# First weight gathers of the sorted experts: from one block between two rounds of scatters to places inside and behind the second round

## The chip, the cores and the metric

The kernel runs on one core of one Trainium2 chip. Its time is the device time of that core in microseconds; the median of three runs of the kernel before is 1017.87 us (1017.54 to 1018.94).

## The reference, cut to what matters

The input `x` is 16 sequences of 128 tokens with 256 features. Two layers follow each other, each with cross-attention and a mixture of experts:

```python
x = x + _L0_xattn_ref(_layernorm(x), ctx_1024, ctx_1024, ...)
x = x + _L0_ffn_ref(_layernorm(x), ...)      # 8 experts, 2 per token, 1 shared expert
x = x + _L1_xattn_ref(_layernorm(x), ctx_1024, ...)
x = x + _L1_ffn_ref(_layernorm(x), ...)      # 16 experts, 4 per token, shared experts
```

The change lies in the first layer's experts, `_L0_ffn_ref`:

```python
h = jnp.einsum('bsd,edh->bseh', x, W1) * jax.nn.silu(jnp.einsum('bsd,edh->bseh', x, W3))
expert_out = jnp.einsum('bseh,ehd->bsed', h, W2)
out = jnp.einsum('bsed,bse->bsd', expert_out, w_full)     # w_full: zero but for 2 experts
hs = jnp.einsum('bsd,dh->bsh', x, Ws1) * jax.nn.silu(jnp.einsum('bsd,dh->bsh', x, Ws3))
out = out + jnp.einsum('bsh,hd->bsd', hs, Ws2)            # the shared expert, all tokens
```

## The kernel before, in words

Each of five engines (PE, ACT, DVE, POOL, SP) runs its own written-out list of instructions, and semaphores order them. Nothing is planned at run time: the order in each list is the order in the code.

In the first layer's expert part the router (`route`, on DVE) picks two experts for each of the 2048 tokens and works out at which row of a sorted table, `sorted_x` in device memory, each token's copy belongs. POOL then scatters the normed rows `xn_all` there, in two rounds `r` (first and second expert of a token) of 16 indirect transfers each (`b`, 128 rows of 1032 bytes; L424). Ahead of each round POOL writes that round's gate weight into the rows' last column (L421), and ahead of the second one it waits until all of the first have landed (L420). All transfers count up the semaphore `scatter`.

The sorted table is cut into 23 tiles of 256 rows, each of one expert. A tile's weights come in two halves `h` of 768 KB, each by one indirect gather into a slot of `w_raw` (`tile_weights(j, h)`, L407). For tile 0 the gather waits for nothing, for tile 1 for two splits of the shared expert's weights, for later tiles for the split of the slot's last contents (`w_lo`). Before the tiles, POOL also reads each tile's labels from the loaded rows (`tile_labels`, L433 and L434), which PE awaits ahead of turning the tile's rows (`tile_turn`, L1343).

While POOL scatters, PE, ACT and DVE compute the shared expert for all tokens (`experts`): eight steps, each with two blocks of twelve up products (L1282, `up`), an activation on ACT (L621), a product on DVE (L1022), a split into high and low parts (L626, L1030), and 24 down products (L1318, `down`), which count up the semaphore `y` twice a step, to `STEPS * 2` = 16 in all. DVE adds the results to `xres` (L1009, `acc`). In the seventh and eighth step ACT and DVE also split tile 0's two weight halves into high and low parts (L573, L971). When all eight steps have been added, PE turns tile 0 and the tiles begin. SP loads the sorted rows of tiles 0 and 1 (L345) once all 32 scatters have landed.

The lists of PE, ACT and DVE are unrolled through the shared expert and the first pair of tiles, then run in a loop over pairs of tiles; POOL's list is unrolled throughout this part.

Of the kernel before, what the change touches and what calls it, by code (L numbers as in the profile page):

```python
# [34 lines left out]
def program(nc, x, ctxT, maskrow, tab_in, ident_in, aw, ab, arow, rw, rrow, fw, sort_in, empty_in, sorted_x, summed, out):  # L35
# [7 lines left out]
    with ctx:  # L43
# [136 lines left out]
        def stage_sems(names, l):  # L180
            return {n: sem(f"{n}_{l}") for n in names}
# [7 lines left out]
              for l in range(2)]  # L189
        FF = [stage_sems(["w_in0", "w_in1", "w_hi", "w_lo", "up", "act", "hid", "hhi", "hlo", "y", "acc",  # L190
                          "route"], l) for l in range(2)]
# [45 lines left out]
        STEPS = 2 * NBLK  # L237
# [133 lines left out]
        def _(pool):  # L371
# [21 lines left out]
            def sorting():  # L393

                pool.wait_ge(TS["const_in"], 16 * 5)
               
                nc.gpsimd.tensor_copy(before_bf[:], sort_c[:, 0:P]).then_inc(TS["const"], 1)
                nc.gpsimd.memset(ones_bf[:], 1.0).then_inc(TS["const"], 1)
                pool.wait_ge(TS["idx"], 1)

                def tile_weights(j, h):

                    if j == 1:
                        pool.wait_ge(FF[0]["w_lo"], 2)
                    elif j > 1:
                        pool.wait_ge(TS["w_lo"], 2 * j + h - 3)
                    nc.gpsimd.indirect_dma_start(  # L407
                        out=w_raw4[2 * (j % 2) + h], out_offset=None, in_=fw[0].rearrange("u p c -> (u p) c"),
                        in_offset=bass.IndirectOffsetOnAxis(ap=w_idx[:, h, j:j + 1], axis=0),
                        bounds_check=2 * E0 * P - 1, oob_is_err=True).then_inc(TS[f"w_in{2 * (j % 2) + h}"], 16)  # L410

                pool.wait_ge(LN["ln_xn"], 2 * B)

                nc.gpsimd.tensor_copy(xn_all[:, :, D], sort_c[:, NSORT:NSORT + B]).then_inc(TS["tlabel"], 1)
                for r in range(2):
                    if r:
                        for j in range(2):
                            for h in range(2):
                                tile_weights(j, h)
                        pool.wait_ge(TS["scatter"], 16 * B)  # L420
                    nc.gpsimd.tensor_copy(xn_all[:, :, D + 1], place_w[:, r, :]).then_inc(TS["tlabel"], 1)  # L421
                    pool.wait_ge(TS["tlabel"], r + 2)
                    for b in range(B):
                        nc.gpsimd.indirect_dma_start(  # L424
                            out=sorted_x, out_offset=bass.IndirectOffsetOnAxis(ap=place[:, r, b:b + 1], axis=0),
                            in_=xn_all[:, b, :], in_offset=None,
                            bounds_check=TILES * TILE - 1, oob_is_err=True).then_inc(TS["scatter"], 16)

                def tile_labels(j):

                    number = xs[:, j % 2, :, D]
                    pool.wait_ge(TS[f"x_in{j % 2}"], 16 * (j // 2 + 1))
                    nc.gpsimd.tensor_copy(tile_w[:, j, :], xs[:, j % 2, :, D + 1]).then_inc(TS["tlabel"], 1)  # L433
                    nc.gpsimd.tensor_copy(tile_to[:, j, :], number).then_inc(TS["tlabel"], 1)  # L434

                def tile_sum(j):

                    pool.wait_ge(TS["ycopy"], j + 1)
                    pool.wait_ge(TS["tlabel"], 3 + 2 * j + 2)
                    if j:  # L440
                        pool.wait_ge(TS[f"y_out{(j - 1) % 2}"], 32 * ((j - 1) // 2 + 1))
                    for c in range(2):
                        nc.gpsimd.indirect_dma_start(  # L443
                            out=summed, out_offset=bass.IndirectOffsetOnAxis(ap=tile_to[:, j, c:c + 1], axis=0),
                            in_=y_sb[:, j % 2, c, :], in_offset=None, bounds_check=TOK + TILE, oob_is_err=True,
                            compute_op=ALU.add).then_inc(TS[f"y_out{j % 2}"], 16)

                tile_labels(0)
                for j in range(1, TILES + 3):
                    if j < TILES:  # L450
                        for h in range(2 if j > 1 else 0):
                            tile_weights(j, h)
                        tile_labels(j)
                    if j >= 3:
                        tile_sum(j - 3)
# [10 lines left out]
            for l in range(2):  # L466
# [60 lines left out]
                if l == 0:  # L527
                    sorting()
                    continue
# [1258 lines left out]
```

## Time and profile before

| what | value |
|---|---|
| median of three runs | 1017.87 us |
| the profiled execution's own time | 1023.66 us |
| its span, first to last instruction | 1021.9 us |
| PE busy | 889.0 us (87%) |
| DVE busy | 655.2 us (64%) |
| ACT busy | 479.7 us (47%) |
| POOL busy | 376.4 us (37%) |
| PE in the chain that ended last | 62% |
| POOL's own queue (software_dynamic) | 46.44 MB, 16.5% of 16 engines' span |
| mean granted PE clock | 0.948 |

A profile is of one execution, and all times in it are counted from its first instruction. PE is the matmul engine; busy times overlap between engines, so they don't add up to the span. The chain that ended last is followed back from the last instruction, each step to what released it. An idle time is put down to the engine that released it, to "issue" where no wait shows, to "remote" where a semaphore was awaited that no recorded instruction explains. The granted clock is the share of PE's full clock that the chip allowed.

### The profile page before, as it was taken

What the parts mean: (1) busy time and instruction counts of PE and PEld (TensorE: products, weight loads), DVE (VectorE), ACT (ScalarE), POOL (GpSimd) and SP (SyncE); (2) the same over time, 40 slices, a digit from 0 to 9 for tenths busy, and PEclk for the clock granted to TensorE, in tenths of its full rate; (3) what the DMA queues carried; (4) which work ended last, traced back from release to release, by engine and by line L of the source; (5) the groups of instructions that cost most, each with busy time, mean ns of one, the idle gap of its engine ahead of it and who ended that gap; (6) DMA issues with size and microseconds to landing.
All of it is one profiled execution on the core that took longest, in us unless ns stands there. A gap on an engine that the chain in (4) does not pass through costs nothing.

```text
span 1021.9 us, 20962 instructions
## 1 busy us (share of the span) xinstructions
PE 889.0 (87%) x7941; PEld 772.9 (76%) x7941; DVE 655.2 (64%) x1367; ACT 479.7 (47%) x796; POOL 376.4 (37%) x390
## 2 busy tenths in 40 slices
PE   4588887777498999999965999978899999999997
PEld 3476765566388999999954777756788888888886
DVE  5767674472175777767759455644966666666666
ACT  3455358531135677766634665585222222222222
POOL 3344235027502888888751231130121212121210
PEclk9799899978599999999986899998999999999999
DMA  7019210004314888888652000010001010101002
GB/s 200 21 30 249 89 68 3 1 16 171 124 62 141 239 228 222 236 228 239 186 119 66 13 23 2 33 32 1 16 16 32 15 31 15 31 15 31 15 1 83
DMA packets 46112, 85.43 MB, mean 84 GB/s; under 512 B 6240, under 2 KB 33120, under 8 KB 45920
## 3 DMA queue, kind: packets, MB, share of 16 engines
q0 software_dynamic: 14784, 46.44, 16.5%
q1 hardware_dynamic: 31264, 38.09, 12.6%
q8 instruction: 45, 0.74, 0.3%
q14 instruction: 19, 0.16, 0.1%
HBM read 63.73 MB, written 20.79 MB: 83 GB/s over the span
## 4 chain that ended last, share of the span: by engine, by line
PE 62%; DVE 12%; issue 8%; ACT 7%; POOL 6%; DMA 4%; DVEq 0%; ACTq 0%; POOLq 0%
PE bank L1282 34%; PE bank L1318 12%; DVE low_f L1120 3%; PE bank L1377 3%; PE bank L1451 3%; PE bank L1557 2%; DMA summed<-y_sb,tile_to 2%; POOL summed L443 2%; PE bank L1478 2%; DMA w_raw<-in_fw,w_idx 1%; PE bank L1530 1%; PE bank L1520 1%; DVE xres L1009 1%; DVE qk L1088 1%; ACT prob L672 1%
## 5 line engine op out<-in xcount | busy, mean ns | idle before, releaser
L1022 DVE TENSOR_TENSOR hid<-bank,act_sb 128x512 f32<-128x512 f32 x88 | 60.9, 692 | 139.0 <-ACT act_sb L621 111.1
L1282 PE MATMUL bank<-xT_hi,w_hi 128*128 128x512 f32 x352 | 142.8, 406 | 6.6 <-DVE hid L1022 3.3
L621 ACT ACTIVATE act_sb<-bank 128x512 f32<-128x512 f32 x88 | 52.7, 598 | 200.5 <-PE bank L1282 166.3
L1282 PE MATMUL bank<-xT_lo,w_hi 128*128 128x512 f32 x352 | 141.6, 402 | 1.7 <-issue 1.7
L1282 PE MATMUL bank<-xT_hi,w_lo 128*128 128x512 f32 x352 | 142.1, 404 | 0.8 <-issue 0.8
L1009 DVE SCALAR_TENSOR_TENSOR xres<-bank,gate,xres 128x256 f32<-128x256 f32 x320 | 132.6, 476 | 0.8 <-PE bank L1318 0.8
L382 POOL TENSOR_TENSOR w_hi<-w_raw,zero_col 128x768 fp32r<-128x768 f32 (+1 forms) x20 | 31.9, 1595 | 254.8 <-PE bank L1318 246.8
L1318 PE MATMUL bank<-w_hi,hid_hi 128*128 128x256 f32 x352 | 100.2, 285 | 11.3 <-issue 5.5
L1282 PE MATMUL bank<-xsT_hi,w_hi 128*128 128x256 f32 x368 | 105.9, 288 | 2.3 <-DVE xsT_lo L976 1.5
L443 POOL DMA_INDIRECT summed<-y_sb,tile_to x46 | 95.6, 2079 | 27.7 <-issue 12.0
L1318 PE MATMUL bank<-w_hi,hid_lo 128*128 128x256 f32 x352 | 99.9, 284 | 6.6 <-issue 6.6
L1318 PE MATMUL bank<-w_lo,hid_hi 128*128 128x256 f32 x352 | 99.7, 283 | 4.7 <-issue 4.6
L1282 PE MATMUL bank<-xsT_hi,w_lo 128*128 128x256 f32 x368 | 102.7, 279 | 0.0
L1282 PE MATMUL bank<-xsT_lo,w_hi 128*128 128x256 f32 x368 | 102.6, 279 | 0.0
L1120 DVE TENSOR_REDUCE low_f<-bank 128x4 f32<-128x512 f32 x128 | 79.4, 683 | 32.0 <-PE bank L1457 24.2
L626 ACT ACTIVATE hid_hi<-hid 128x512 fp32r<-128x512 f32 x88 | 55.6, 632 | 91.1 <-PE bank L1318 54.6
L1282 PEld LDWEIGHTS bank<-xT_hi,w_hi 128*128 128x128 f32 x352 | 67.8, 193 | 21.9 <-issue 5.2
L573 ACT ACTIVATE w_hi<-w_raw 128x1536 fp32r<-128x1536 f32 x46 | 68.0, 1481 | 31.3 <-DMA w_raw<-in_fw,w_idx 31.0
L971 DVE TENSOR_TENSOR w_lo<-w_raw,w_hi 128x1536 fp32r<-128x1536 f32 x46 | 80.6, 1752 | 2.1 <-ACT w_hi L573 2.1
L1282 PEld LDWEIGHTS bank<-xT_lo,w_hi 128*128 128x128 f32 x352 | 67.9, 193 | 17.3 <-issue 1.1
L1318 PEld LDWEIGHTS bank<-w_hi,hid_hi 128*128 128x128 f32 x352 | 66.6, 189 | 17.5 <-DVE hid_lo L1030 7.4
L1282 PEld LDWEIGHTS bank<-xT_hi,w_lo 128*128 128x128 f32 x352 | 68.5, 195 | 14.1 <-issue 1.1
(200 smaller groups left out, 2196.5 us busy)
## 6 DMA issues: line engine op xcount, KB each, us to landing
w_raw<-in_fw SPq DMA_DIRECT2D x18, 384.0 KB, 3.0
sorted_x<-empty_row SPq DMA_DIRECT2D x2, 2967.0 KB, 20.4
xs<-sorted_x SPq DMA_DIRECT2D x23, 258.0 KB
ctx_raw<-in_ctxT SPq DMA_DIRECT2D x8, 512.0 KB, 4.4
summed<-empty_row SPq DMA_DIRECT2D x1, 2304.0 KB, 26.9
xres<-in_x SPq DMA_DIRECT2D x4, 512.0 KB, 8.1
xn_all<-summed SPq DMA_DIRECT2D x4, 512.0 KB, 5.6
out_x<-xres SPq DMA_DIRECT2D x4, 512.0 KB, 3.0
```

Source lines behind the costliest of these rows:

```text
L382: nc.gpsimd.tensor_tensor(w_hi[par][:, 0:W], raw, zero_col[:].to_broadcast([P, W]), ALU.subtract).then_inc(f["w_hi"], 1)
L443: nc.gpsimd.indirect_dma_start(out=summed, out_offset=bass.IndirectOffsetOnAxis(ap=tile_to[:, j, c:c + 1], axis=0), in_=y_sb[:, j % 2, c, ...
L573: nc.scalar.activation(w_hi4[s][:], w_raw4[s], ACT.Copy).then_inc(TS["w_hi"], 1)
L621: nc.scalar.activation(act_sb[:, (ls * J + j) % 2, :], bank[2 * ((ls * J + j) % 2) + 1][:], ACT.Silu).then_inc(f["act"], 1)
L626: nc.scalar.activation(hid_hi[:, ls % 2, j, :], hid[:, (ls * J + j) % 2, :], ACT.Copy).then_inc(f["hhi"], 1)
L971: nc.vector.tensor_tensor(w_lo4[s][:], w_raw4[s], w_hi4[s][:].bitcast(F32), ALU.subtract).then_inc(TS["w_lo"], 1)
L1009: nc.vector.scalar_tensor_tensor(out=rows, in0=bank[4 + 2 * (ls % 2) + sub // 2][:, D * (sub % 2):D * (sub % 2 + 1)], scalar=gate[:, ds(it ...
L1022: nc.vector.tensor_tensor(hid[:, r, :], bank[2 * r][:], act_sb[:, r, :], ALU.mult).then_inc(f["hid"], 1)
L1120: nc.vector.tensor_reduce(low_f[:, b % 2, r, :], bank[r][:].rearrange("p (h t) -> p h t", h=GRP), AX.X, ALU.max, negate=True).then_inc(a[" ...
L1282: last = nc.tensor.matmul(dst, lh, rh, start=(i == 0), stop=(i == len(pairs) - 1))
L1318: last = nc.tensor.matmul(dst, h, w, start=(i == 0), stop=(i == len(pairs) - 1))
L1377: last = nc.tensor.matmul(bank[5 + q][:, D * c:D * (c + 1)], left, right, start=(h == 0 and i == 0), stop=(h == 1 and i == len(todo) - 1))
```

## The change

The four gathers of tiles 0 and 1 no longer stand between the two rounds. Tile 0's halves are issued inside the second round, after the scatters with `b` = 3 and `b` = 11. Tile 1's first half is issued behind the last scatter. Then POOL waits until `y` has reached 12 of 16 (six of eight shared steps), and issues tile 1's second half. The labels of tiles 0 and 1 and the gathers of tile 2 come behind it, as in the code that follows.

```diff
                 for r in range(2):
                     if r:
-                        for j in range(2):
-                            for h in range(2):
-                                tile_weights(j, h)
                         pool.wait_ge(TS["scatter"], 16 * B)
                     nc.gpsimd.tensor_copy(xn_all[:, :, D + 1], place_w[:, r, :]).then_inc(TS["tlabel"], 1)
                     pool.wait_ge(TS["tlabel"], r + 2)
...
                             bounds_check=TILES * TILE - 1, oob_is_err=True).then_inc(TS["scatter"], 16)
+                        if r and b in (3, 11):
+                            tile_weights(0, b // 8)
+                tile_weights(1, 0)
+                pool.wait_ge(FF[0]["y"], STEPS * 2 - 4)
+                tile_weights(1, 1)
```

## Rows read from the trace of the kernel before

**Rows 1.** Waits, 205 to 310 us: who waited for whom; us, times, longest.
```profile
ACT act_sb L621 <- remote: 34.2, 2, 23.4
```

**Rows 2.** Chain in order of time: start, us, what, count.
```profile
231.91 5.61 PE bank L1282 x24
...
240.39 5.38 PE bank L1282 x23
...
275.62 7.57 PE bank L1282 x22
283.19 2.87 PE bank L1318 x24
286.06 5.61 PE bank L1282 x24
...
300.14 5.96 PE bank L1318 x48
```

**Rows 3.** Timeline of PE: start, us, engine, line, what, count [idle before <-releaser].
```profile
242.80 0.40 PE L1282 MATMUL bank<-xT_lo,w_hi 128*128 128x512 f32 x1
...
245.94 0.40 PE L1282 MATMUL bank<-xT_lo,w_hi 128*128 128x512 f32 x1 [0.17 <-issue]
246.18 0.28 PE L1318 MATMUL bank<-w_hi,hid_hi 128*128 128x256 f32 x1
...
248.92 0.28 PE L1318 MATMUL bank<-w_hi,hid_hi 128*128 128x256 f32 x1
...
270.72 0.37 PE L1318 MATMUL bank<-w_lo,hid_hi 128*128 128x256 f32 x1 [1.73 <-issue]
...
307.05 0.66 PE L1343 MATMUL bank<-ident,xs 128*128 128x128 f32 x4 [0.97 <-DVE xres L1009]
```

**Rows 4.** Timeline of ACT, 237 to 294 us.
```profile
237.56 0.60 ACT L621 ACTIVATE act_sb<-bank 128x512 f32<-128x512 f32 x1 [0.82 <-PE bank L1282]
...
262.99 0.60 ACT L621 ACTIVATE act_sb<-bank 128x512 f32<-128x512 f32 x1 [23.45 <-remote]
...
275.69 0.60 ACT L621 ACTIVATE act_sb<-bank 128x512 f32<-128x512 f32 x1 [10.71 <-remote]
...
293.60 1.47 ACT L573 ACTIVATE w_hi<-w_raw 128x1536 fp32r<-128x1536 f32 x1
```

**Rows 5.** Timeline of POOL, 223 to 290 us.
```profile
223.51 1.66 POOL L424 DMA_INDIRECT sorted_x<-xn_all,place  x1 [0.99 <-POOL xn_all L421]
...
244.42 0.97 POOL L424 DMA_INDIRECT sorted_x<-xn_all,place  x1 [0.30 <-issue]
245.69 1.05 POOL L407 DMA_INDIRECT w_raw<-in_fw,w_idx  x1 [0.30 <-issue]
...
250.69 0.22 POOL L421 COPY xn_all<-place_w 128x16 f32<-128x16 f32 x1
251.76 1.06 POOL L424 DMA_INDIRECT sorted_x<-xn_all,place  x1 [0.85 <-POOL xn_all L421]
...
271.02 0.97 POOL L424 DMA_INDIRECT sorted_x<-xn_all,place  x1 [0.30 <-issue]
...
277.46 0.19 POOL L434 CAST tile_to<-xs 128x2 int32<-128x2 f32 x1
289.23 1.05 POOL L407 DMA_INDIRECT w_raw<-in_fw,w_idx  x1 [11.59 <-DVE w_lo L971]
```

**Rows 6.** GB/s in 40 slices of 0.125 us; from 225, 245 and 270 us.
```profile
GB/s 0 0 0 0 0 33 429 396 198 0 0 0 0 0 0 0 0 0 0 0 297 396 297 66 0 0 0 0 0 0 231 297 396 132 0 0 0 0 0 0
...
GB/s 66 0 0 0 0 0 0 231 297 396 132 0 0 0 0 0 0 0 0 246 49 0 295 98 0 0 49 49 492 295 393 393 442 295 344 295 344 442 295 492
...
GB/s 429 363 264 0 0 0 0 0 0 0 330 396 297 33 0 0 0 0 0 0 231 363 396 66 0 0 0 0 0 0 0 0 0 0 0 0 0 0 50 173
```

**Rows 7.** Stretches: length, busy us (count) by engine, granted clock, DMA share, GB/s.
```profile
251.00:260.00 9.00, 2.74 (x7) 1.94 (x7) 0.00 (x0) 0.00 (x0) 6.41 (x7) 0.50 0.85 327
260.00:273.00 13.00, 3.41 (x9) 2.39 (x9) 2.08 (x4) 1.23 (x2) 9.25 (x10) 0.50 0.29 105
```

## The prediction

> **What bounds the kernel now.** I read the page's share table and chain first, then the waits, the timeline of each engine and the transfer rates around the changed lines. PE carries 62% of the chain, so what counts is when PE gets through its shared-expert products (the eight steps ahead of the tiles) and starts the tiles. There the list of waits between 205 and 310 us has an odd entry near its head: ACT waited twice, 34.2 us together, for something that is no engine's record [rows 1]. The chain shows the normal beat: a step is 24 up products in 5.61 us and 24 down products in 2.87 us, with a hole from 245.8 to 275.6 [rows 2].
>
> What the hole is: PE's 24 down products from 246.18 to 270.72 come 1.02 us apart [rows 3] where 0.12 is normal [rows 2]. Before that the signals went late. Of the up products that begin at 240.2 the twelfth starts at 242.80 and the last at 245.94 [rows 3]; ACT, which needs only their completion, takes them at 262.99 and 275.69 [rows 4], 19.8 and 29.3 us late. One step earlier ACT started at 237.56 on products that ended at 237.52 [rows 2, 4]. So completions stop reaching the others between 237.5 and 243.2, PE itself crawls from about 245.6, and both come free at 275.6.
>
> Its price: at 246.18 five down and three up blocks are left, 5 x 2.87 + 3 x 5.61 = 31.2 us, which would end at 277.4. They end at 306.1 [rows 2]. The hole costs 28.7 us, and the first tile's turn follows 0.97 us behind the end, at 307.05 [rows 3].
>
> What runs beside it: POOL scatters round one from 223.51 to 245.39, issues four gathers from 245.69, then round two from 251.76 to 271.99 [rows 5]. Scatter bytes flow from 225.6 to 246.4, gather bytes from 247.4, and the last scatter bytes stop at 273.0 [rows 6]. PE is released 2.6 us after that. Between 251 and 260 the DMA engines are 85% busy, between 260 and 273 only 29%, and PE crawls in both [rows 7].
>
> **The change, part by part.** *Four gathers removed from between the rounds.* POOL now has nothing there but the wait for round one. Its bytes stop at 246.4; I take landing at 246.7 (246.4 is the low end; 250.69, when POOL's copy ran without a wait for it, the high end). The first scatter comes 1.1 us behind (0.22 copy and the 0.85 idle shown in its row [rows 5]), at 247.8 instead of 251.76.
>
> *Two gathers set into round two.* A scatter takes (271.02 - 251.76)/15 = 1.28 us, a gather about 1.3 [rows 5]. The last scatter starts at 247.8 + 15 x 1.28 + 2 x 1.3 = 269.6 and ends at 270.6, 1.4 us earlier than now.
>
> *The hole itself.* The price of a pause is not in the trace of before, so I bound it. Release came 2.6 us after the last scatter bytes [rows 2, 6]. In the new order bytes stop at 246.4 and start again 2.1 us after the first scatter's issue (223.51 to 225.6 in round one [rows 5, 6]), at 249.9: a silence of 3.5 us, longer than 2.6. Today that silence lasts 1.0 us, as the gathers fill it. At one end it frees PE at 249.0, at the other it frees nothing and the hole ends 1.4 us earlier with the last scatter. I take the first, since the bytes are the nearest thing to the release in the rows. PE has then started 7 of 24 down products (the seventh at 248.92 [rows 3]); 17 x 0.12 = 2.0 us are left, so they end at 251.0 and not 249.05: 2.0 us lost.
>
> *Round two fills the same path again.* In round one completions went late 12 to 17.6 us after the first bytes, and PE's own pace fell after 20 us. From 249.9 that gives 262 to 267.5 and 269.9. Release is 3.6 us after POOL's last scatter, as now (271.99 to 275.6), at 274.2. PE's crawl of 4.3 us costs about 4 us, and a slow start behind it 2.4 us (22 products took 7.57 us from 275.62, where 22 x 0.234 = 5.15 are normal [rows 2]; the granted clock had been at 0.50, the lower of its two levels, through the crawl [rows 7]). ACT's late signals may stop the next up block a little sooner; with that I take 7 us, between 0 if the path does not fill again and 12 if the signals stop PE from 264 on.
>
> Sum: 28.7 - 2.0 - 7.0 = 19.7 us gained, the shared experts end at 286.4. The profiled execution took 1023.66 us (span 1021.9, 1.76 around it), which gives 1003.96; the median of the timed runs stood 5.79 lower, so 998.2. I forecast 998.
>
> *What the moved work meets then.* Tile 0's second half is gathered after twelve scatters: 247.8 + 12 x 1.28 + 1.3 = 264.5. The first gather's bytes came 1.7 us after its issue at 245.69 [rows 5, 6], and 768 KB at 327 GB/s [rows 7] take 2.4: it lands about 268.6. ACT takes it 12.5 us before the end of the shared products (293.60 against 306.1 [rows 4, 2]), that is at 273.9: covered by 5.3 us. Tile 1's first half goes out at 270.9 and lands about 275. Its second half waits for twelve `y`, the sixth of eight down blocks, which ends at 294.5 now, 11.6 us before the end, then at 274.8. Queued behind that wait on POOL are the labels of tiles 0 and 1 (277.46 was the last now [rows 5]) and the two gathers of tile 2. PE's turn needs tile 0's labels at 287.4, so the wait hides by 10 us; it would cost if the end came within 2 us of the twelfth `y`. The rows of tiles 0 and 1 arrive with the last scatter, 1.4 us earlier than now, about 275: no bound while the products end at 286. SP's queue keeps its order. The tiles themselves have the same instructions, so I carry the gain to the end unchanged.
>
> **A rule that speaks against it.** The trace has PE crawling with the DMA engines 29% busy [rows 7], after the last gather's bytes. The Trainium skill ("DMA: Bandwidth & Descriptors", section "Queues, rings and completion order") says that each DMA engine alternates between its queues packet by packet. By that rule gathers could hold another queue's packet only for a packet's time, their place would not matter, and the time would be that of the first rival below. The rows agree as far as the time from 260 to 273 goes.
>
> **Rivals.**
> 1. *Scatters alone hold the hole, and a short pause does not free it: no change.* For it: the lateness began by 243.2, 2.5 us before the first gather's issue at 245.69; with scatters alone from 260 on nothing got better; the gather of 289.23 disturbs nothing, as blocks keep 5.61 us around it [rows 2]. Also, release came 3.6 us after POOL's last scatter had ended, and POOL's new pause is 245.39 to 247.8, only 2.4. Against: in round one the same scatters ran 12 us and more without harm, so the path empties as well as fills. Time: 1.4 us from the earlier last scatter, 1016.5.
> 2. *Slower: the gathers behind the twelfth `y` bunch.* Tile 1's second half and both of tile 2 now go out in one row on POOL from about 294.9 if the hole stays; before, tile 2's went alone at 289.23 and later. Three times 768 KB at the 327 GB/s of the flood [rows 7] is 7.2 us. If such a flood makes PE crawl, as from 251 to 260, it loses about 6 of these 7 us and 2.4 for the clock: 1016.5 + 8.4 = 1025. It decides if gathers, not scatters, hold PE. Against: the one at 289.23.
> 3. *The hole belongs to profiled executions only.* Then the shared products already end at 277.4 in the timed runs, and tile 0's second half, landing at 268.6 where 264.9 is wanted, comes up to 3.7 us late: about +3, 1021. Against: timed runs are only 5.79 us below the profiled one, not 28.7.
>
> **How the numbers follow.** A difference under 0.2%, 2 us, can't be told from none here (the three runs lie 1.4 us apart). The forecast has 0.50, all of it faster; rival 1 0.30, within 2 us; rival 2 0.12 and rival 3 0.08, both slower. So faster 0.50, same 0.30, slower 0.20. The forecast's own range runs from 28.7 - 4 for the late half tile (993) to 2 + 12 us lost with 3 more for the wait chain (1006). To take in rival 1 and most of rival 3 the range is 991 to 1021; rival 2 and small tails stay out.
>
> **What would show it.** Right: no scatter or gather bytes between 246.4 and about 249.9; ACT's wait without a record ends near 249 and not at 262.99; PE at 0.12 us per down product by 250; a shorter second crawl that ends near 274; the first tile's turn near 287. Rival 1: first turn near 305.6, ACT still starting near 262. Rival 2: wide gaps on PE near 296 to 303. Rival 3: a profile that gains 20 us with timed runs that don't. The forecast is wrong if the crawl goes on past 252, whatever the gathers do.

## The result, and the profile after

The kernel after takes 1001.53 us (median of ten runs, 997.89 to 1012.29), the kernel before 1018.4 us beside it (1017.29 to 1024.22): a ratio of 0.9836, 95% interval 0.9805 to 0.9868. The forecast was 998. The profiled execution took 997.36 us, its span is 995.6 us. In the rows of after every line from the scatters on stands 2 higher than in the kernel before, and 3 lower in POOL's loop of scatters: L421 is the scatter, L418 the label copy, L1284 `up`, L1320 `down`, L623 ACT's activation, L575 and L973 the split of a tile's weights on ACT and DVE.

The spans differ by 26.3 us, in three parts. The first scatter starts at 219.78 and not at 223.51 [rows 5]; those 3.7 us came up before anything that was changed, and differ from execution to execution (219.52 to 226.75 in the profiles below). From the first scatter to the first tile's turn it took 63.0 us where it had been 83.5: 20.5 us, in the changed stage. The rest behind that turn was 2.1 us shorter. The medians differ by 16.9 us only: the profiled execution of before lay 5 us above its median (1023.66 against 1018.4), that of after 4 us below. To compare a time of after with one of before in this stage, add 3.7.

POOL and the second engine of interest, DVE, after (start, length, engine, line, what, idle before and its releaser):

```profile
240.69 0.97 POOL L421 DMA_INDIRECT sorted_x<-xn_all,place  x1 [0.30 <-issue]
243.57 0.21 POOL L418 COPY xn_all<-place_w 128x16 f32<-128x16 f32 x1 [1.91 <-DMA sorted_x<-xn_all,place]
244.59 1.00 POOL L421 DMA_INDIRECT sorted_x<-xn_all,place  x1 [0.81 <-POOL xn_all L418]
...
250.22 1.05 POOL L407 DMA_INDIRECT w_raw<-in_fw,w_idx  x1 [0.30 <-issue]
...
256.96 2.45 POOL L421 DMA_INDIRECT sorted_x<-xn_all,place  x1 [0.30 <-issue]
...
263.63 1.05 POOL L407 DMA_INDIRECT w_raw<-in_fw,w_idx  x1 [0.30 <-issue]
...
268.88 0.98 POOL L421 DMA_INDIRECT sorted_x<-xn_all,place  x1 [0.30 <-issue]
270.17 1.05 POOL L407 DMA_INDIRECT w_raw<-in_fw,w_idx  x1 [0.31 <-issue]
271.53 1.69 POOL L407 DMA_INDIRECT w_raw<-in_fw,w_idx  x1 [0.30 <-issue]
```

```profile
256.81 1.76 DVE L973 TENSOR_TENSOR w_lo<-w_raw,w_hi 128x1536 fp32r<-128x1536 f32 x1 [2.27 <-issue]
```

The transfer rate after, in slices of 0.125 us, from 240, 245 and 256 us:

```profile
GB/s 66 0 0 0 0 0 0 231 297 396 132 0 0 0 0 0 0 33 462 363 198 0 0 0 0 0 0 0 0 0 0 0 0 0 0 0 0 0 0 0
...
GB/s 0 0 0 0 0 0 0 0 0 330 429 264 33 0 0 0 0 0 0 0 0 0 0 297 396 297 66 0 0 0 0 0 0 231 297 429 99 0 0 0
...
GB/s 297 396 132 0 0 0 0 0 0 132 363 363 198 0 0 0 0 0 0 0 0 0 0 0 0 0 0 0 0 0 0 66 429 363 198 0 0 0 0 0
```

Round one's bytes stop in the slice of 242.5; the next come at 246.1. The forecast had a silence of 3.5 us there, and it is 3.4 (the last packet starts at 242.8, the next at 246.2), where before the gathers left 1.0 [rows 6]. The third row shows a second silence, inside round two, that nobody asked for: 257.7 to 259.9. It belongs to the scatter of 2.45 us above; more on it below.

What PE and ACT did (timelines, same columns):

```profile
243.78 0.60 ACT L623 ACTIVATE act_sb<-bank 128x512 f32<-128x512 f32 x1 [8.01 <-remote]
...
269.05 1.49 ACT L575 ACTIVATE w_hi<-w_raw 128x1536 fp32r<-128x1536 f32 x1 [6.58 <-DMA w_raw<-in_fw,w_idx]
```

```profile
242.93 0.38 PE L1320 MATMUL bank<-w_hi,hid_lo 128*128 128x256 f32 x1 [0.21 <-issue]
243.63 0.38 PE L1320 MATMUL bank<-w_lo,hid_hi 128*128 128x256 f32 x1 [0.32 <-issue]
243.85 0.28 PE L1320 MATMUL bank<-w_hi,hid_hi 128*128 128x256 f32 x1
243.97 0.28 PE L1320 MATMUL bank<-w_hi,hid_lo 128*128 128x256 f32 x1
...
246.00 0.40 PE L1284 MATMUL bank<-xT_hi,w_hi 128*128 128x512 f32 x1
...
276.36 0.58 PE L1320 MATMUL bank<-w_hi,hid_hi 128*128 128x256 f32 x1 [4.73 <-DVE hid_lo L1032]
276.74 0.41 PE L1320 MATMUL bank<-w_hi,hid_lo 128*128 128x256 f32 x1
...
281.43 0.41 PE L1320 MATMUL bank<-w_lo,hid_hi 128*128 128x256 f32 x1
282.82 0.66 PE L1345 MATMUL bank<-ident,xs 128*128 128x128 f32 x4 [0.97 <-DVE xres L1011]
```

ACT's wait without a record is 8.0 us once, where it was 34.2 in two [rows 1]. It ends at 243.78, about 1.1 us after round one's last bytes, and from 243.85 PE is back at 0.12 us per down product. So the jam (completions late, then PE at a crawl) still began in round one; the silence ended it. The same stretches of windows as [rows 7], and one more (length, then busy us and count of PE, PE's weight load, DVE, ACT and POOL, granted clock, DMA share, GB/s):

```profile
251.00:260.00 9.00, 9.00 (x52) 7.81 (x51) 5.45 (x9) 3.47 (x6) 7.17 (x7) 1.00 0.43 148
260.00:273.00 13.00, 11.63 (x74) 10.29 (x72) 5.63 (x10) 3.61 (x6) 10.26 (x10) 1.00 0.48 158
273.00:280.00 7.00, 3.64 (x17) 3.64 (x18) 5.55 (x13) 1.71 (x3) 2.91 (x7) 0.64 0.79 283
```

PE had 7 and 9 matmuls in the first two stretches before [rows 7]; now it has 52 and 74. The third stretch is the new loss, and the chain of waits tells where it comes from:

```profile
240.69 2.31 DMA sorted_x<-xn_all,place
256.96 2.45 POOL sorted_x L421
263.63 5.39 DMA w_raw<-in_fw,w_idx
269.05 1.50 ACT w_hi L575
276.36 5.50 PE bank L1320 x24
```

Tile 0's second weight half, gathered at 263.63, lands at 269.0. ACT stands at its split and waits 6.58 us; queued behind it are the activations of the eighth step, then DVE, and PE's last down block starts 4.73 us late. Having idled, PE runs that block at the lower of its two clock levels: each product 0.41 us long where 0.28 was normal, granted clock 0.64 over the stretch (0.50 from 276.4 to 281.4), 5.50 us for 24 products instead of 2.87.

The loss against an undisturbed stage (277.4 on the clock of before, 273.7 here) closes: about 0.8 us in the first jam (the up block of 246.00 would have begun at 240.39 - 3.7 + 8.48 = 245.2), 4.73 of waiting and 2.6 of low clock make 8.1, and 273.7 + 8.1 is 281.8, where the last product ends.

### The profile page after: what moved, and what is told of

It reads as the page before. It is cut to its first block, busy times and chain, and to the rows that moved or that the text cites. A ratio compares the mean times of both kernels' runs of the same rounds, so it can differ in the third digit from the quotient of the medians.

```text
span 995.6 us, 20963 instructions
## 1 busy us (share of the span) xinstructions
PE 877.6 (88%) x7941; PEld 766.3 (77%) x7941; DVE 655.2 (66%) x1367; ACT 480.5 (48%) x796; POOL 379.0 (38%) x390
## 4 chain that ended last, share of the span: by engine, by line
PE 59%; DVE 13%; POOL 8%; issue 8%; ACT 7%; DMA 4%; POOLq 0%; DVEq 0%; ACTq 0%
PE bank L1284 32%; PE bank L1320 10%; PE bank L1379 4%; DVE low_f L1122 4%; PE bank L1453 3%; PE bank L1559 2%; DMA summed<-y_sb,tile_to 2%; POOL sorted_x L421 2%; POOL summed L445 2%; PE bank L1480 2%; DMA w_raw<-in_fw,w_idx 1%; PE bank L1532 1%; DVE xres L1011 1%; PE bank L1522 1%; POOL w_raw L407 1%
## 5 line engine op out<-in xcount | busy, mean ns | idle before, releaser
L1284 PE MATMUL bank<-xT_hi,w_hi 128*128 128x512 f32 x352 | 141.6, 402 | 5.2 <-DVE hid L1024 3.0
L1284 PE MATMUL bank<-xT_hi,w_lo 128*128 128x512 f32 x352 | 141.1, 401 | 0.0
L1284 PE MATMUL bank<-xT_lo,w_hi 128*128 128x512 f32 x352 | 141.1, 401 | 0.0
L623 ACT ACTIVATE act_sb<-bank 128x512 f32<-128x512 f32 x88 | 52.6, 598 | 168.4 <-PE bank L1284 158.7
L1024 DVE TENSOR_TENSOR hid<-bank,act_sb 128x512 f32<-128x512 f32 x88 | 60.8, 691 | 108.3 <-ACT act_sb L623 106.4
L1320 PE MATMUL bank<-w_hi,hid_hi 128*128 128x256 f32 x352 | 100.8, 286 | 10.2 <-DVE hid_lo L1032 10.0
L1284 PE MATMUL bank<-xsT_hi,w_hi 128*128 128x256 f32 x368 | 106.2, 289 | 2.2 <-DVE xsT_lo L978 1.5
L1284 PE MATMUL bank<-xsT_hi,w_lo 128*128 128x256 f32 x368 | 103.5, 281 | 0.0
L1284 PE MATMUL bank<-xsT_lo,w_hi 128*128 128x256 f32 x368 | 103.3, 281 | 0.0
L1320 PE MATMUL bank<-w_hi,hid_lo 128*128 128x256 f32 x352 | 100.5, 286 | 0.2 <-issue 0.2
L1320 PE MATMUL bank<-w_lo,hid_hi 128*128 128x256 f32 x352 | 99.9, 284 | 0.3 <-issue 0.3
L973 DVE TENSOR_TENSOR w_lo<-w_raw,w_hi 128x1536 fp32r<-128x1536 f32 x46 | 80.6, 1753 | 10.3 <-ACT w_hi L575 8.1
L575 ACT ACTIVATE w_hi<-w_raw 128x1536 fp32r<-128x1536 f32 x46 | 68.2, 1484 | 36.9 <-DMA w_raw<-in_fw,w_idx 36.6
L1284 PEld LDWEIGHTS bank<-xT_hi,w_hi 128*128 128x128 f32 x352 | 67.1, 191 | 18.8 <-ACT rt L779 2.3
L1284 PEld LDWEIGHTS bank<-xT_lo,w_hi 128*128 128x128 f32 x352 | 67.2, 191 | 16.1
L1320 PEld LDWEIGHTS bank<-w_hi,hid_hi 128*128 128x128 f32 x352 | 67.2, 191 | 15.7 <-DVE hid_lo L1032 12.3
L1284 PEld LDWEIGHTS bank<-xT_hi,w_lo 128*128 128x128 f32 x352 | 67.8, 193 | 12.8
```

Source lines behind the costliest of these rows:

```text
L575: nc.scalar.activation(w_hi4[s][:], w_raw4[s], ACT.Copy).then_inc(TS["w_hi"], 1)
L623: nc.scalar.activation(act_sb[:, (ls * J + j) % 2, :], bank[2 * ((ls * J + j) % 2) + 1][:], ACT.Silu).then_inc(f["act"], 1)
L973: nc.vector.tensor_tensor(w_lo4[s][:], w_raw4[s], w_hi4[s][:].bitcast(F32), ALU.subtract).then_inc(TS["w_lo"], 1)
L1024: nc.vector.tensor_tensor(hid[:, r, :], bank[2 * r][:], act_sb[:, r, :], ALU.mult).then_inc(f["hid"], 1)
L1284: last = nc.tensor.matmul(dst, lh, rh, start=(i == 0), stop=(i == len(pairs) - 1))
L1320: last = nc.tensor.matmul(dst, h, w, start=(i == 0), stop=(i == len(pairs) - 1))
```

## The experiments

The theory after the first look: a silence of POOL's transfers frees PE; where the gathers stand matters only through the silences that they fill or leave. The rivals: the four gathers in one go hold PE; something else that falls into that time starts the jam. "Before" is the kernel before, measured beside each. Times from the first scatter to the first tile's turn are called the stage (83.5 us before, 63.0 after).

**The wait alone, one place ahead of the block.**

```diff
+                        pool.wait_ge(TS["scatter"], 16 * B)
                         for j in range(2):
                             for h in range(2):
                                 tile_weights(j, h)
-                        pool.wait_ge(TS["scatter"], 16 * B)
```

> The kernel before, with only the wait for round one moved ahead of the four gathers; the block of four stays whole. Pause theory (the silence of POOL's transfers frees PE): bytes stop near 246.4 of the kernel before's clock, POOL issues the gathers about 2 us later, PE is back at 0.12 us per down product by 249 and the hole of 28.7 us shrinks to 1 to 3. The gathers take 4 x 1.3 us, so round two ends 2 to 3 us later than before (near 274) and tile 0's labels come near 280; the first tile's turn is then near 281 and not 307.05, and the time falls by about 26 us, to 990 to 995. Block theory (it is the four gathers in one go that hold PE): the block is still there, PE crawls from the first gather's bytes until round two ends, and the time is 1016 to 1021.

Measured: 998.33 us, ratio 0.979 (0.9754 to 0.9826). The block of four runs from 246.56 to 251.95 and its bytes flow at 300 GB/s, with PE at full pace beside them. Its windows:

```profile
245.00:250.00 5.00, 4.65 (x31) 4.10 (x30) 3.63 (x8) 2.35 (x4) 2.83 (x3) 1.00 0.31 111
250.00:260.00 10.00, 10.00 (x56) 8.63 (x55) 6.59 (x11) 4.44 (x6) 7.62 (x8) 1.00 0.78 300
```

Against 251 to 260 before (DMA share 0.85, PE busy 2.74 of 9 us [rows 7]) this is the same flood, and PE is busy all of the time. The block theory falls, and with it the premise of rival 2. One moved wait gives as much as the whole change. The first turn came at 280.62 (282.1 on the clock of before), near the 281 expected, with 4.27 us of PE's idle ahead of it, since tile 0's labels wait for the later last scatter; the time is still 3 us above the expectation, as I had taken the gain of 26 us from a profile that lay 5 us above the median.

**A gather in the pause.** The kernel after, but tile 0's first half goes out ahead of the wait.

```diff
                     if r:
+                        tile_weights(0, 0)
                         pool.wait_ge(TS["scatter"], 16 * B)
...
-                        if r and b in (3, 11):
-                            tile_weights(0, b // 8)
+                        if r and b == 11:
+                            tile_weights(0, 1)
```

> The kernel after, but tile 0's first half is gathered between the rounds, ahead of the wait for round one, so that its 768 KB flow where the kernel after has no bytes. Pause theory: the gap without bytes shrinks from about 3 us to under 1.5, PE is not released between the rounds and crawls until the last scatter has landed: the time goes back to 1014 to 1020. Block theory: one gather is no block, PE is free in round two, and the time is that of the kernel after, 998 to 1004.

Measured: 1013.82 us, ratio 0.9962 (0.9935 to 0.9989), 0.2 us below the range expected. One gather, 768 KB, takes back three quarters of the gain. The gap between the rounds is 1.0 us here (packets at 243.7 and 244.7), as in the kernel before. ACT's late starts, with its waits:

```profile
248.72 0.60 ACT L624 ACTIVATE act_sb<-bank 128x512 f32<-128x512 f32 x1 [12.00 <-remote]
...
254.46 0.60 ACT L624 ACTIVATE act_sb<-bank 128x512 f32<-128x512 f32 x1 [3.76 <-remote]
...
271.50 0.60 ACT L624 ACTIVATE act_sb<-bank 128x512 f32<-128x512 f32 x1 [15.06 <-remote]
```

The jam is loosened in between but lasts until 271.5, after the last scatter. So not the number of gathers decides, but whether the silence stays.

**All four behind the last scatter.**

```diff
-                        if r and b in (3, 11):
-                            tile_weights(0, b // 8)
-                tile_weights(1, 0)
-                pool.wait_ge(FF[0]["y"], STEPS * 2 - 4)
-                tile_weights(1, 1)
+                for j in range(2):
+                    for h in range(2):
+                        tile_weights(j, h)
```

> The kernel after, but with all four gathers behind the last scatter and without the wait for twelve y. Pause theory: freed as in the kernel after; tile 0's second half is issued about 5 us later than at 263.63 and lands near 274, so the last down block starts 4 to 6 us later than at 276.36: the time is that of the kernel after plus 4 to 6, 1004 to 1008. Block theory: no block lies between the rounds, so no hole either, but the block behind round two makes PE crawl for the seventh and eighth step: 1010 to 1018.

Measured: 1008.19 us, ratio 0.9897 (0.9863 to 0.9931). The time is at the upper end of the range expected, its make-up is not as expected. Here PE did slow down a second time, in round two, from 266.8 on, and tile 0's first half was late as well:

```profile
268.98 0.37 PE L1318 MATMUL bank<-w_hi,hid_hi 128*128 128x256 f32 x1 [1.14 <-issue]
...
274.62 0.37 PE L1318 MATMUL bank<-w_hi,hid_lo 128*128 128x256 f32 x1 [1.82 <-issue]
```

```profile
277.61 1.48 ACT L573 ACTIVATE w_hi<-w_raw 128x1536 fp32r<-128x1536 f32 x1 [18.47 <-DMA w_raw<-in_fw,w_idx]
```

So the second crawl of the forecast exists. Why had it not come in the profile of the kernel after?

**One wait more in round two.** The kernel before with nothing moved.

```diff
                             ... oob_is_err=True).then_inc(TS["scatter"], 16)
+                        if r and b == B // 2 - 1:
+                            pool.wait_ge(TS["scatter"], 16 * (B + B // 2))
```

> The kernel before with one line more and nothing moved: after the eighth scatter of round two POOL waits until it has landed. The block of four gathers stays between the rounds. Pause theory: bytes stop near 261.5 for some 3 us, PE is freed at about 263.5 and not at 275.6, and the eight scatters left (10 us) are too few to fill the path again; the shared products end near 295 instead of 306, and the time falls by 9 to 12 us, to 1006 to 1009, though POOL's last scatter is 3 us later. If only the end of all transfers frees PE, the hole ends 3 us later and the time rises to about 1021.

Measured: 1012.38 us, ratio 0.9916 (0.9885 to 0.9946). Bytes pause from 263.1 to 265.8, and ACT is released at 264.41, as the pause theory says, 11 us before the time of the kernel before:

```profile
264.41 0.60 ACT L623 ACTIVATE act_sb<-bank 128x512 f32<-128x512 f32 x1 [7.86 <-remote]
...
274.43 0.60 ACT L623 ACTIVATE act_sb<-bank 128x512 f32<-128x512 f32 x1 [8.04 <-remote]
```

But the eight scatters that are left were not too few: ACT waits again, 8.04 us until 274.43, and PE crawls from 272.97 to 275.81. That is 7 to 9 us after the bytes came back, where round one had taken 12 or more. The expectation missed there: the gain is 6 us between the medians (8.6 us by the ratio) and not 9 to 12, with runs spread from 1003.13 to 1019.13.

**Is it PE's own list?** In the traces of before and after PE's queue reads a block of its list 17 us after the first scatter, in the midst of the lateness. 128 waits, already met, shift that read.

```diff
+                    for _ in range(128):
+                        pe.wait_ge(s_ident, 16)
                     pe.wait_ge(a["aw_lo"], 2)
```

> The kernel before, with 128 further waits on a semaphore that is already set near the start of PE's list, where PE waits for weights anyway; POOL's part is untouched. In both traces PE's queue reads 16 KB of its list 17.0 us after the first scatter, just when the completions turn late (packet of 1.5 us, at 240.5 in the kernel before). Rival theory (that read starts the hole): the read moves by half its period of 20.8 us, to about 6.6 us after the first scatter, and the late completions move with it, to about 230 to 234; time changes by over 5 us. Pause theory (the run of scatter bytes without a gap starts it): ACT's last punctual start and the first late one stay where they are against the first scatter (14 us behind it), the hole keeps 28 to 30 us, and the time stays within 3 us of the kernel before.

Measured: 1019.76 us, ratio 1.0018 (0.9993 to 1.0043). The read moved to 12.3 us after the first scatter (by 4.8 us and not 10). The last punctual activation stayed 14.0 us behind the first scatter (235.40 against 221.37; before, 237.56 against 223.51 [rows 4, 5]):

```profile
235.40 0.60 ACT L621 ACTIVATE act_sb<-bank 128x512 f32<-128x512 f32 x1 [0.83 <-PE bank L1282]
...
252.09 0.60 ACT L621 ACTIVATE act_sb<-bank 128x512 f32<-128x512 f32 x1 [14.71 <-remote]
```

The read of the list is not what starts it. The kernel with the gap by hand (below) shows the same without a change to PE's list: there the read came 23.4 us behind the first scatter, and completions were late from 10.0 us on.

**The gathers earlier, and again.** In the kernel after, `b in (1, 5)` with `tile_weights(0, b // 4)` in place of `(3, 11)`.

> The kernel after, but tile 0's halves are issued after the scatters with b = 1 and b = 5, not 3 and 11. If the late second half is the loss that is left (the last down block waits 4.7 us for DVE, then runs at half the clock), its gather goes out 6 x 1.28 = 7.7 us sooner, the wait goes and the time falls by 5 to 9 us, to 992 to 997. If instead gathers inside round two cost PE by themselves, PE crawls from about 250 on and the time rises to over 1005.

Measured: 996.26 us, ratio 0.9778 (0.9745 to 0.9811), the late half gone, the stage 57.3 us. PE's turn then waited for the labels behind the last scatter:

```profile
276.84 0.63 PE L1345 MATMUL bank<-ident,xs 128*128 128x128 f32 x4 [3.45 <-POOL tile_to L436]
```

In this profile, too, one scatter was long: 2.14 us from 262.88, while DVE's split of tile 0's second half ran from 262.42 to 264.18. In the kernel after the pair is 256.96 to 259.41 and 256.81 to 258.57; in the kernel with the wait moved, 257.33 to 259.47 and 256.86 to 258.62. Each time POOL's transfer ends 0.84 or 0.85 us after DVE's split. A guess from that: DVE's split holds up POOL, POOL leaves about 2 us without bytes, and this accidental silence kept the second crawl away. (With the wait moved, the gathers' bytes still filled the queue at 257; its gap, 1.6 us from 266.94, came with the other split, 265.35 to 267.11.)

**The split behind the shared steps.** The last kernel, with the splits of tile 0 taken out of the seventh and eighth step and put behind them on both engines.

```diff
-                        tile_weights_high(0, ls - (STEPS - 2))
...
                     experts(f, J, 0, True, between)
+                    for s in range(2):
+                        tile_weights_high(0, s)
```

> The kernel with the earlier half (gathers behind b = 1 and b = 5), but ACT's and DVE's split of tile 0's weights stands behind the eight shared steps instead of inside the seventh and eighth. Theory (DVE's split of 1.76 us holds POOL's transfer: POOL's long one of 1.8 to 2.45 us ends 0.85 us after DVE's split each time, and the 2 us without bytes that this leaves keep the second round from filling the path): no transfer of round two takes over 1.5 us, no gap of over 1.2 us in round two's bytes, and PE crawls from about 262 to 272; time 1003 to 1010 with the split on the path. Rival (the gathers among the scatters keep the path open): PE keeps its pace to the end of the shared products, and only the split's chain is added: 1000 to 1003.

Measured: 1004.29 us, ratio 0.9849 (0.9816 to 0.9881). The gathers stand as before among the scatters; no scatter after 248.2 takes 1.2 us or more, no gap in round two after that is longer than 1.0 us, and PE crawls. The transfer rate from 260 us, and PE:

```profile
GB/s 99 66 33 0 363 363 297 33 33 0 0 0 0 0 231 297 396 66 131 0 0 0 0 0 198 264 396 165 0 0 33 0 0 33 33 429 363 264 0 0
```

```profile
264.84 0.40 PE L1284 MATMUL bank<-xT_hi,w_hi 128*128 128x512 f32 x1 [1.12 <-issue]
...
272.58 0.78 PE L1284 MATMUL bank<-xT_lo,w_hi 128*128 128x512 f32 x1 [0.83 <-issue]
```

So gathers among the scatters don't keep the jam away by themselves. That the gap left by DVE's split does so fits this pair of profiles, but one pair doesn't show it: with the splits back in place a second profile (below) crawls too. The Trainium skill ("SBUF — State Buffer", section "SBUF: two separate sides") says that POOL and DVE share a pair of ports, which one takes whole for an instruction while the other stands, that a DVE instruction with two inputs in SBUF takes it so against a POOL instruction that reads SBUF, and that POOL, locked out, can't write the descriptors of a transfer. The pairs of rows above agree as far as POOL waits for DVE; the other way round DVE's split took 1.76 us also where a transfer was running as it began.

**Side by side, and with both gathers under the label copies.** POOL idles 0.8 to 1.0 us behind each label copy [rows 5]; a third kernel issues tile 0's halves there.

```diff
                     nc.gpsimd.tensor_copy(xn_all[:, :, D + 1], place_w[:, r, :]).then_inc(TS["tlabel"], 1)
+                    tile_weights(0, r)
...
-                        if r and b in (3, 11):
-                            tile_weights(0, b // 8)
-                tile_weights(1, 0)
-                pool.wait_ge(FF[0]["y"], STEPS * 2 - 4)
-                tile_weights(1, 1)
+                for h in range(2):
+                    tile_weights(1, h)
```

> The kernel after, but tile 0's halves are issued right behind POOL's two label copies (one ahead of round one, one behind the wait for round one), where POOL idles 0.8 to 1.0 us anyway; both halves of tile 1 stand behind the last scatter, without the wait for y. Against the earlier half this saves POOL about 1.6 us up to the last scatter, on which the first tile's rows now wait: 993 to 996. The stretch without bytes between the rounds falls from 3.2 to some 2.2 us: if that is too short to free PE, the hole is back and the time is over 1008.

Measured: 994.55 us, ratio 0.9784 (0.9741 to 0.9826), stage 55.4 us. Then all three on one chip:

> The kernel after itself, side by side with the next two on one chip: 999 to 1003.

> The kernel with tile 0's gathers under the label copies, a second time. If its lead over the kernel after comes from the late second half (4.7 us of PE's wait, and the low clock behind it), it stays 5 to 8 us ahead of the kernel after: 993 to 996. If it was chance between calls, the two lie within 2 us.

> The kernel with tile 0's gathers behind b = 1 and b = 5, a second time. In its trace PE's first turn waits 3.45 us for tile 0's labels, against 2.31 with the gathers under the copies, and the turn itself comes 0.5 us later; so it should lie 0 to 2 us behind that kernel, 4 to 7 us ahead of the kernel after: 994 to 997.

Measured: the kernel after 999.15 us, ratio 0.9811 (0.9792 to 0.983); under the copies 997.17, 0.9781 (0.9755 to 0.9806); earlier half 999.51, 0.9823 (0.9798 to 0.9847). The first is as expected; the second leads by 2 us, not 5 to 8, and the third is 2.5 us above its range: the earlier half has no lead here. Its new profile says why. The late half is gone again, but the second crawl is back (PE with idle of up to 1.02 us between products from 264.7 to 272.6), as one scatter had begun just ahead of DVE's split (257.11 to 258.87) and the next began only 0.7 us before its end: it became 1.53 us long, too little for a gap. In the second profile of the kernel after it came too:

```profile
273.77 0.37 PE L1320 MATMUL bank<-w_lo,hid_hi 128*128 128x256 f32 x1 [0.80 <-issue]
275.18 0.28 PE L1320 MATMUL bank<-w_hi,hid_hi 128*128 128x256 f32 x1 [0.31 <-issue]
280.01 0.58 PE L1320 MATMUL bank<-w_hi,hid_hi 128*128 128x256 f32 x1 [2.44 <-DVE hid_lo L1032]
```

**A gap by hand.** The kernel with the gathers under the copies, and behind the ninth scatter of round two a wait for its landing.

```diff
+                        if r and b == B // 2:
+                            pool.wait_ge(TS["scatter"], 16 * (B + B // 2 + 1))
```

> The kernel with tile 0's gathers under the label copies, and one wait more: after the ninth scatter of round two POOL waits until it has landed. In the repeats the second crawl came back where DVE's split left a gap of 1.7 us or less in round two's bytes, and stayed away with 2.0 to 2.3 us. If a gap is what keeps it away, a gap of about 3 us by hand does so each time: PE without idle to the end of the shared products, the first turn 57 to 58 us behind the first scatter (55.4 and 59.6 without the wait), and times of 994 to 998 with a narrower spread. If the gap by hand does not hold it off, the wait only puts the last scatter back by 2.3 us: 998 to 1001.

Measured: 997.73 us, ratio 0.9777 (0.9746 to 0.9808), runs from 994.48 to 1000.48. PE kept its pace through round two, from 248.9 to the end of the shared products but for 0.2 us, yet the stage took 60.8 us: in this execution the jam of round one began earlier. A product that ended at 231.08, 10.0 us behind the first scatter, reached ACT 1.6 us late, the next one 5.3 us late, and PE's block from 236.59 took 12.35 us where 5.8 are normal. That cost about what the second jam would have. The half of the expectation on PE held, the time is that of the kernel without the wait (997.17), and the spread is no narrower.

```profile
232.67 0.60 ACT L623 ACTIVATE act_sb<-bank 128x512 f32<-128x512 f32 x1 [5.23 <-remote]
...
258.91 0.60 ACT L623 ACTIVATE act_sb<-bank 128x512 f32<-128x512 f32 x1 [7.94 <-PE bank L1284]
```

The second row shows more than PE's pace does. The twelfth product of PE's block from 251.66 ended at 254.63, and ACT took it only at 258.91: round two had begun to jam as well. The last packet ahead of the gap starts at 258.17; 0.7 us later ACT is released, and behind the gap it waits for no late completion. A gap put there for the purpose undid a jam that had begun.

The profiles together (gap: the longest stretch between the starts of two packets on POOL's queue, between the first and the last bytes of round two's scatters):

| kernel | gap, us | second crawl | stage, us |
|---|---|---|---|
| all behind | 1.0, at its start | 266.8 to 277.5 | 71.3 |
| split behind | 1.2, at its start | 264.8 to 272.6 | 67.7 |
| earlier half, second profile | 1.0 | 264.7 to 272.6 | 64.2 |
| after, second profile | 1.6 | 270.9 to 275.2 | 64.6 |
| under the copies, second profile | 1.7 | 273.1 to 274.5 | 59.6 |
| wait alone moved | 1.6 | none | 58.6 |
| earlier half | 1.9 | none | 57.3 |
| under the copies | 1.9 | none | 55.4 |
| after | 2.2 | none | 63.0 |
| gap by hand | 2.9 | none | 60.8 |

With 1.0 to 1.2 us the crawl came in all three, with 1.9 and more in none of four, with 1.6 or 1.7 in two of three. These are ten profiles of seven kernels that differ in more than the gap; only in the gap by hand, and in the one wait in round two above, was a gap the one thing changed.

## The prediction, point by point

*A pause between the rounds frees PE.* Right, and for the reason given. The silence is 3.4 us (3.5 forecast), PE is back at 243.85, 247.6 on the clock of before (249.0 forecast). Two sizes were off to the safe side: the release came about 1.1 us after the last bytes, not 2.6, so the first jam cost 0.8 us and not 2.0. The crawl's pace in the kernel before was 1.07 us a product (24.54 us for 23 steps), not the 1.02 stated; no term hangs on it. That the silence and not the gathers' new place did it is shown by the wait moved alone and by the gather put into the pause.

*Round two fills the path again, 7 us.* The term that failed in the forecast's profile: measured 0 there. The mechanism is real, but DVE's split of tile 0's weights, which runs in the seventh and eighth step and so in round two once these steps are early, left a gap that I had not seen coming; that this gap held the crawl off is the reading that fits the profiles best, not one that a run isolates. In the second profile of the kernel after the crawl came, at a smaller size. So the term is no constant but lies between the ends named, by execution.

*Tile 0's second half is covered by 5.3 us.* Wrong, and by the failure of the step before: the cover was counted against an end at 286.4 that had the 7 us in it. Without the crawl ACT wants the half 7 us sooner, and its gather went out 2.8 us later on top, held up by the long scatters (at 263.63, where 264.5 - 3.7 = 260.8 was said). That cost 4.73 us, and 2.6 for the clock. The forecast had priced just this in rival 3 (up to 3.7 us late) and in the lower end of its own range, but not in its sum.

*The sum.* 28.7 - 8.1 = 20.6 us gained in the shared products against 19.7 forecast. That it fits is luck: a loss of 7 us that did not come was replaced by one of 7.3 us that was not counted; only the pause's part was forecast as it came.

*The wait on twelve `y` hides.* Right: tile 1's second half went out at 271.53, 0.30 us behind the transfer before it, so the wait held nothing.

*The rivals.* Scatters alone hold the hole: half true, since scatters alone do make one (all four behind), but a short pause ends it. Gathers that bunch: at 277.87 and 279.20 tile 2's two gathers flowed without harm of that size, and the block beside a busy PE speaks against it. Only in profiled executions: the timed runs gained 17 us, so they had the hole too. The record has a span and a granted clock for each of them, so whether recording itself takes part in the jam stays open. The rule set against the change, the packet-wise turn of the queues (the Trainium skill, "DMA: Bandwidth & Descriptors", section "Queues, rings and completion order"), agrees with the block that did no harm. The time of the first rival did not follow from it, since the place of a gather mattered in another way: one in the pause fills the silence.

## What to carry over

When an engine crawls with waits that no record explains, look for a stream without a gap on another engine's queue, and try one wait in that stream before moving work: here a wait put one place earlier did as much as rearranging the gathers. Count a cover against every end that the other terms of the sum allow, the good one too, as what comes early meets what was late enough. Take a second profile before believing a gain of a few microseconds: the earlier half stood 5 us below the kernel after when the two were measured apart (996.26 and 1001.53) and level with it side by side (999.51 and 999.15).

## What the runs showed of the hardware

PE's completions reach the others late while POOL's indirect scatters stream without a gap, at a DMA share of only 0.29 [rows 7]: by up to 29 us, and PE itself then falls to one product in about a microsecond. In round one, with no gap of over 1.3 us, completions came late in all fourteen profiles. A product that ended 14.0 us after the first scatter was still taken at once in the profiles of before and after, and the next, at 19.7 and 19.6 us, was late. With a gather ahead of round one, a product at 10.0 or 12.8 us was already late in two of three profiles. A silence of 3.1 to 3.6 us between the rounds undid the jam in all ten profiles that have one, and one of 1.0 us in none of four; in round two gaps of 1.9 to 2.9 us undid it or held it off. After the one of 2.8 us in the kernel with one wait in round two it was back within 9 us.

What it is that fills is open. It is not PE's reading of its list, nor the rate of bytes, as the gathers' 300 GB/s ran beside a PE at full pace. Scatters of fewer bytes, or with fewer of them under way at once, were not tried. Nor do the runs part the scatters' bytes from POOL's issuing of them, as both paused together, or tell whether it counts that scatters write device memory while gathers read it.

DVE's split of 128x1536 (1.76 us) held each transfer that POOL began while it ran, in all 18 cases where tile 0's splits met one: the transfer ended 0.84 to 0.93 us after the split, at a length of up to 2.45 us where 0.97 is normal. Transfers that were already running when the split began took 0.97 to 1.23 us.

Of the kernels here the runs name no best one. The wait alone moved (0.979 of the kernel before), the earlier half (0.9778, then 0.9823), the gathers under the label copies (0.9784 and 0.9781), the gap by hand (0.9777) and the kernel after (0.9836 and 0.9811) lie close together, with intervals that overlap; side by side the gathers under the copies were 2 us ahead of the kernel after. In the profiles without a second crawl its stage and that of the earlier half are bounded by something new: PE's first turn waits 2.31 and 3.45 us for the labels of tile 0, which come with the last scatter.
